# Attention values and row sums in one full-width matmul, with copies out of PSUM, on eight cores

**Profiler page.** The page is one execution under the profiler, slowest core; times in us unless marked ns, Lnnn a source line. Parts: engine busy times, 40 slices in busy tenths (PEclk is TensorE's granted clock), DMA queues, the critical chain, the costliest instruction groups (busy, mean ns, idle before and its releaser), DMA issues.

```text
span 1615.3 us, 20376 instructions; the slowest of 8 cores (1593.6 to 1615.3 us)
## 1 busy us (share of the span) xinstructions
PE 1441.0 (89%) x7424; PEld 587.9 (36%) x7424; DVE 651.5 (40%) x869; ACT 552.3 (34%) x597; POOL 135.5 (8%) x212
## 2 busy tenths in 40 slices
PE   1566987798699999999999899899999999999997
PEld 0222433334244444333333333333333333333332
DVE  5775432242144469765564312432123321233113
ACT  3554012102201324323324344434443444444441
POOL 0000002301210000000001100111001100012000
PEclk8778998999799999999999999999999999999998
DMA  9634548766774455200026412865137731486214
GB/s 249 221 92 130 153 117 258 218 193 195 229 244 151 108 156 146 63 1 1 0 39 95 77 53 82 154 124 85 53 77 152 128 75 40 104 162 111 55 53 117
DMA packets 62303, 192.27 MB, mean 119 GB/s; under 512 B 7040, under 2 KB 7168, under 8 KB 59392
## 3 DMA queue, kind: packets, MB, share of 16 engines
q0 software_dynamic: 28512, 73.41, 25.0%
q1 hardware_dynamic: 33696, 117.56, 23.1%
HBM read 222.40 MB, written 20.97 MB: 151 GB/s over the span
## 4 chain that ended last, share of the span: by engine, by line
PE 67%; DMA 14%; DVE 7%; issue 5%; ACT 4%; POOL 2%; SPq 0%; DVEq 0%; ACTq 0%; POOLq 0%
PE PS L596 14%; PE PS L582 13%; PE PS L501 8%; PE PS L634 8%; PE PS L553 7%; DMA ZI<-w2l 6%; PE PS L489 5%; DMA SC<-fc1s 4%; PE PS L614 4%; PE PS L547 3%; POOL ZO L390 1%; PE PS L528 1%; DVE W1B L813 1%; ACT RR L768 1%; DMA SC<-fc2s 1%
## 5 line engine op out<-in xcount | busy, mean ns | idle before, releaser
L779 ACT ACTIVATE PT<-PS,NBP 128x2048 bf16<-128x2048 f32 x96 | 188.8, 1967 | 257.9 <-PE PS L614 257.9
L489 PE MATMUL PS<-H,W1B 128*128 128x512 bf16 x1024 | 240.6, 397 | 29.7 <-ACT Y L696 12.6
L596 PE MATMUL PS<-H,WR 128*128 128x512 bf16 x1024 | 241.6, 385 | 13.5 <-DVE Y L1008 5.9
L582 PE MATMUL PS<-Y,BR 128*128 128x512 fp8e4 x1024 | 234.8, 380 | 5.6 <-DVE Y L1008 5.6
L501 PE MATMUL PS<-Y,W2B 128*128 128x512 bf16 x1024 | 226.2, 382 | 9.8 <-DVE X L886 9.6
L696 ACT ACTIVATE Y<-PS,CO 128x512 bf16<-128x512 f32 x128 | 86.8, 688 | 352.4 <-PE PS L489 352.4
L489 PEld LDWEIGHTS PS<-H,W1B 128*128 128x128 bf16 x1024 | 102.4, 101 | 160.5 <-issue 53.2
L425 POOL DMA_DIRECT2D WR<-wa x160 | 84.4, 528 | 883.0 <-PE PS L596 855.5
L785 ACT ACTIVATE PT<-PS,NBP 128x1024 bf16<-128x1024 f32 (+3 forms) x128 | 94.7, 790 | 170.0 <-PE PS L614 170.0
L1008 DVE TENSOR_SCALAR Y<-PS,CO 128x512 fp8e4<-128x512 f32 x128 | 95.1, 749 | 135.7 <-PE PS L596 135.7
L501 PEld LDWEIGHTS PS<-Y,W2B 128*128 128x128 bf16 x1024 | 100.3, 99 | 134.0 <-issue 16.9
(11 more groups left out here) (74 smaller groups left out, 972.9 us busy)
## 6 DMA issues: line engine op xcount, KB each, us to landing
WR<-wa POOLq DMA_DIRECT2D x160, 256.0 KB, 4.9
QI<-fc1q SPq DMA_DIRECT2D x32, 512.0 KB, 6.3
SC<-fc1s SPq DMA_DIRECT2D x32, 512.0 KB, 7.7
QI<-fc2q SPq DMA_DIRECT2D x32, 512.0 KB, 5.0
SC<-fc2s SPq DMA_DIRECT2D x32, 512.0 KB, 8.3
ZI<-w2l POOLq DMA_DIRECT2D x8, 2048.0 KB, 14.3
BR<-w SPq DMA_DIRECT2D x32, 512.0 KB, 3.2
X<-x SPq DMA_DIRECT2D x4, 2048.0 KB, 15.8
```

Source lines behind the costliest of these rows:

```text
L489: mm = e.matmul(bank(c, i % 4), c.W1B[:, 1024 * g + 128 * fo:1024 * g + 128 * (fo + 1)], hs(c, s, g, 1), start=(g == 0), stop=(g == NCH - 1))
L582: mm = e.matmul(pb, c.BR[:, 4096 * (b % 2) + 128 * g:4096 * (b % 2) + 128 * (g + 1)], c.Y1[:, W * g:W * (g + 1)], start=(g == 0), stop=(g ...
L596: mm = e.matmul(pb, c.WR[:, 1024 * (a % 4) + 128 * g:1024 * (a % 4) + 128 * (g + 1)], rhs, start=(g == 0), stop=(g == NCH - 1))
L779: e.activation(out=c.PT[:, 2048 * (t % 2):2048 * (t % 2 + 1)], in_=c.PS[:, 0:2048], func=AF.Exp, scale=0.125, bias=c.NBP[:, p:p + 1]).then ...
```

**Timings so far.**

| | before |
|---|---|
| median of 3 runs | 1623.01 us (1613.51 to 1635.83) |
| profiled execution, span of its slowest core | 1615.3 us |
| spans of the eight cores | 1593.6 to 1615.3 us |
| TensorE (PE) busy | 1441.0 us, 89% |
| VectorE (DVE) busy | 651.5 us, 40% |
| ScalarE (ACT) busy | 552.3 us, 34% |
| GpSimd (POOL) busy | 135.5 us, 8% |
| PE busy from 1000 to 1200 us | 191.75 us of 200 |
| PE busy from 1200 to 1400 us | 193.41 us of 200 |
| granted TensorE clock from 1000 to 1400 us | 0.99 |

**Computes.**

```python
xn = _layernorm(x)                          # x: (8, 2048, 1024)
x = x + attn0(xn) + ffn0(xn)                # attn0: softmax over an axis of length 1; ffn0: dequantized, silu
xn = _layernorm(x)
# attn1: 16 heads of 64, causal
dots = jnp.einsum('bhtd,bhsd->bhts', q, k) * hs ** (-0.5)
dots = jnp.where(causal, dots, -jnp.inf)
attn = jax.nn.softmax(dots, axis=-1)
out = jnp.einsum('bhts,bhsd->bhtd', attn, v)
y = out.reshape(Bx, Tx, -1) @ w_proj.T + b_proj
# ffn1: relu, hidden layer and second weight rounded to a 4+3-bit float
x = x + y + ffn1(xn)
```

**Modification.** V is stored in blocks of 192 columns for each key block and head pair: head 0's 64 columns, 64 ones, head 1's 64 columns. A 128-column slice of such a block is the weight of one matmul that gives a head's values on one half of the partitions and its row sums on the other; head 0 uses bank 4 and head 1 bank 5. When a unit is done, VectorE copies the value halves to SBUF (CB), ScalarE takes two logarithms of the sums' halves, and the multiplication reads CB. The next unit's matmuls wait for the copies and the logarithms. The squared norms of both heads come from one matmul with a block-diagonal matrix of ones (OB), and the bound is the maximum over the two halves. To make room, AO holds two token blocks, and WR and BR lie where the weights of Q were, so they are loaded when the last Q matmul is done. Eight pieces of fill work are held until after the last group, and a projection tile follows one other tile where it followed two.

```diff
@@ plan
-        if t - 2 in ends:
-            ready.append(ends[t - 2])
-        upto = PRE + ((t + 1) * (total - PRE)) // n
+        if t - 3 in ends:
+            ready.append(ends[t - 3])
+        upto = PRE + ((t + 1) * (total - PRE - HELD)) // n
-PJ_GAP = 2
+PJ_GAP = 1
+VCUT = 86
+HELD = 8
@@ memory
-    c.AO = at("AO", 16384, BF16, RW)
+    c.WR = at("WR", 4096, BF16, RW)
+    c.BR = at("BR", 8192, FP8, RW + 8 * KB)
+    c.AO = at("AO", 8192, BF16, RW + 16 * KB)
+    c.VB = at("VB", 192 * (128 - VCUT), BF16, RT)
+    c.CB = at("CB", 512, F32, RP + 10 * KB)
-    c.V = at("V", 16384, BF16, RY)
+    c.VA = at("VA", 192 * VCUT, BF16, RY)
+def v_block(c, kb, p):
+    n = 8 * kb + p
+    return (c.VA, 192 * n) if n < VCUT else (c.VB, 192 * (n - VCUT))
+def v_ones(c, kb, p, h):
+    t, o = v_block(c, kb, p)
+    return t[:, o + 64 * h:o + 64 * h + 128]
@@ sync and gpsimd, ahead of the first loads of BR and WR
-    e.wait_ge(c.sLD, ld(7, 9))
+    e.wait_ge(c.sQT, 88)
@@ gpsimd
+    e.wait_ge(c.sLD, ld(7, 9))
+    for t, n in ((c.VA, VCUT), (c.VB, 128 - VCUT)):
+        e.memset(bass.AP(t, 64, [[192 * n, 128], [192, n], [1, 64]]), 1.0).then_inc(c.sVO, 1)
@@ tensor, norm
-        for h in range(2):
-            r = slice(64 * h, 64 * h + 64)
-            mm = e.matmul(bank(c, 4 + 2 * (m % 2) + h), c.ON[r, :], c.SQN[r, o:o + W], start=True, stop=True)
-        mm.then_inc(c.sNT, 1)
+        e.matmul(bank(c, 4 + m % 4), c.OB[:, :], c.SQN[:, o:o + W], start=True, stop=True).then_inc(c.sNT, 1)
@@ tensor, pv
         if k == 0 and u >= 1:
-            e.wait_ge(c.sNM, u)
-        for pb, ones in ((4, False), (5, True)):
-            for b in range(2):
-                for h in range(2):
-                    mm = e.matmul(c.PS[64 * h:64 * h + 64, 512 * pb + lo:512 * pb + W],
-                                  c.ON[:, 64 * h:64 * h + 64] if ones else c.V[:, vo:vo + 64],
-                                  c.PT[:, o + lo:o + 512], ...)
+            e.wait_ge(c.sCP, u)
+            e.wait_ge(c.sLR, 3 * u - 1)
+        for b in range(2):
+            for h in range(2):
+                mm = e.matmul(bank(c, 4 + h, lo, W - lo), v_ones(c, kb, p, h), c.PT[:, o + lo:o + 512], ...)
@@ scalar, recip
-        e.activation(out=c.RR[:, :], in_=bank(c, 5), func=AF.Ln, scale=2.0 ** LN_SHIFT).then_inc(c.sLR, 1)
+        e.activation(out=c.RR[0:64, :], in_=c.PS[64:128, 2048:2560], func=AF.Ln, scale=2.0 ** LN_SHIFT
+                     ).then_inc(c.sLR, 1)
+        e.activation(out=c.RR[64:128, :], in_=c.PS[0:64, 2560:3072], func=AF.Ln, scale=2.0 ** LN_SHIFT
+                     ).then_inc(c.sLR, 1)
@@ vector, norms
-        e.tensor_reduce(out=c.NM[:, o:o + 2], in_=three(c.PS[:, 512 * (4 + 2 * (m % 2)):512 * (6 + 2 * (m % 2))], 2),
-                        axis=AX.X, op=ALU.max).then_inc(c.sNR, 1)
+        e.tensor_reduce(out=c.NM[:, o:o + 1], in_=bank(c, 4 + m % 4), axis=AX.X, op=ALU.max).then_inc(c.sNR, 1)
@@ vector, attention: take_out behind the unit's last group, divide one group later
-                e.tensor_tensor(out=ao, in0=bank(c, 4), in1=c.RR[:, :], op=ALU.mult).then_inc(c.sNM, 1)
+    def take_out(u, t):
+        e.wait_ge(c.sPV, t + 1)
+        if u >= 1:
+            e.wait_ge(c.sNM, u)
+        e.tensor_copy(out=c.CB[0:64, :], in_=c.PS[0:64, 2048:2560])
+        e.tensor_copy(out=c.CB[64:128, :], in_=c.PS[64:128, 2560:3072]).then_inc(c.sCP, 1)
+    def divide(u):
+        s, p = divmod(u, 8)
+        if s >= 2 and p == 0:
+            e.wait_ge(c.sFT, order.index(("pj", s - 2, NCH - 1)) + 1)
+        e.wait_ge(c.sCP, u + 1)
+        e.wait_ge(c.sLR, 3 * u + 3)
+        e.tensor_tensor(out=ao(c, s, p), in0=c.CB[:, :], in1=c.RR[:, :], op=ALU.mult).then_inc(c.sNM, 1)
```

More of the change, by code:

```diff
@@ L36 @@
     "sR0", "sR1", "sR2", "sR3", "sB0", "sB1", "sFT", "sFE",
-    "sSC", "sEX", "sMK", "sPV", "sLR", "sNM",
+    "sVO", "sSC", "sEX", "sMK", "sPV", "sCP", "sLR", "sNM",
     "sXL0", "sXL1", "sXL2", "sXL3", "sXO", "sOU0", "sOU1", "sOU2", "sOU3",
@@ L148, in build_nc @@
     RX, RH, RW, RS, RT, RP, RY = 0, 64 * KB, 96 * KB, 128 * KB, 144 * KB, 160 * KB, 172 * KB
-    SM = 204 * KB
+    SM = 204 * KB + 256
     c.X = at("X", 16384, F32, RX)
@@ L162, in build_nc @@
     c.ZI = at("ZI", 4096, F32, RT)
-    c.WR = at("WR", 4096, BF16, RT)
-    c.BR = at("BR", 8192, FP8, RT + 8 * KB)
+    c.VB = at("VB", 192 * (128 - VCUT), BF16, RT)
     c.LN = at("LN", 3072, F32, RP)
@@ L188, in build_nc @@
     c.BQ = small("BQ", 8, F16, 2)
-    c.NM = small("NM", 128, F32, 4)
-    c.NMR = small("NMR", 32, F32, 4)
-    c.NB = small("NB", 16, F32, 4)
+    c.NM = small("NM", 64, F32, 4)
+    c.NMR = small("NMR", 16, F32, 4)
+    c.NB = small("NB", 8, F32, 4)
+    c.NBX = small("NBX", 8, F32, 4)
     c.NBP = small("NBP", 8, F32, 4)
     c.OM = small("OM", 128, BF16, 2)
-    c.ON = small("ON", 128, BF16, 2)
+    c.OB = small("OB", 128, BF16, 2)
     c.TRI = small("TRI", 128, BF16, 2)
@@ L270, in over, with v_heads, ao @@
     return ap.unsqueeze(1).broadcast_to([128, k, W])
+def v_block(c, kb, p):
+    n = 8 * kb + p
+    return (c.VA, 192 * n) if n < VCUT else (c.VB, 192 * (n - VCUT))
+def v_heads(c, kb, p, n):
+    t, o = v_block(c, kb, p)
+    return bass.AP(t, o, [[t.shape[1], 128], [192, n], [128, 2], [1, 64]])
+def v_ones(c, kb, p, h):
+    t, o = v_block(c, kb, p)
+    return t[:, o + 64 * h:o + 64 * h + 128]
+def ao(c, s, p):
+    o = 1024 * p + W * (s % 2)
+    return c.AO[:, o:o + W]
 def ln_small(c, i, k):
@@ L374, in pool_program @@
     e.memset(c.OM[:, :], 1.0 / D)
-    e.memset(c.ON[:, :], 1.0).then_inc(c.sME, 1)
+    e.memset(c.OB[:, :], 0.0).then_inc(c.sME, 1)
+    e.wait_ge(c.sME, 1)
+    e.memset(c.OB[0:64, 0:64], 1.0).then_inc(c.sME, 1)
+    e.wait_ge(c.sME, 2)
+    e.memset(c.OB[64:128, 64:128], 1.0).then_inc(c.sME, 1)
+    e.wait_ge(c.sME, 3)
     def load_vo(m):
@@ L473, in a0_unit @@
         mt.then_inc(c.sA0, 1)
-    e.wait_ge(c.sME, 1)
+    e.wait_ge(c.sME, 3)
     stats(0)
@@ L520, in norm @@
         e.wait_ge(c.sNS, m + 1)
-        if m >= 2:
-            e.wait_ge(c.sNR, m - 1)
+        if m >= 4:
+            e.wait_ge(c.sNR, m - 3)
         else:
-            e.wait_ge(c.sLD, ld(6 + m, 5))
+            e.wait_ge(c.sLD, ld(6 + m // 2, 5))
         o = sqn(m)
-        for h in range(2):
-            r = slice(64 * h, 64 * h + 64)
-            mm = e.matmul(bank(c, 4 + 2 * (m % 2) + h), c.ON[r, :], c.SQN[r, o:o + W], start=True, stop=True)
-        mm.then_inc(c.sNT, 1)
+        e.matmul(bank(c, 4 + m % 4), c.OB[:, :], c.SQN[:, o:o + W], start=True, stop=True).then_inc(c.sNT, 1)
     for s in range(NS):
@@ L594, in work @@
         for g in range(4 * q, 4 * q + 4):
-            rhs = hs(c, s, g, 1) if kind == "f1" else c.AO[:, 2048 * g + W * s:2048 * g + W * (s + 1)]
+            rhs = hs(c, s, g, 1) if kind == "f1" else ao(c, s, g)
             mm = e.matmul(pb, c.WR[:, 1024 * (a % 4) + 128 * g:1024 * (a % 4) + 128 * (g + 1)],
@@ L624, in pv @@
         if k == 0 and u >= 1:
-            e.wait_ge(c.sNM, u)
-        for pb, ones in ((4, False), (5, True)):
-            for b in range(2):
-                kb = k + b
-                lo = max(0, 128 * (kb - 4 * s))
-                for h in range(2):
-                    vo = 1024 * kb + 128 * p + 64 * h
-                    o = 2048 * (t % 2) + 1024 * b + 512 * h
-                    mm = e.matmul(c.PS[64 * h:64 * h + 64, 512 * pb + lo:512 * pb + W],
-                                  c.ON[:, 64 * h:64 * h + 64] if ones else c.V[:, vo:vo + 64],
-                                  c.PT[:, o + lo:o + 512],
-                                  start=(kb == 0), stop=(kb == 4 * s + 3))
+            e.wait_ge(c.sCP, u)
+            e.wait_ge(c.sLR, 3 * u - 1)
+        for b in range(2):
+            kb = k + b
+            lo = max(0, 128 * (kb - 4 * s))
+            for h in range(2):
+                o = 2048 * (t % 2) + 1024 * b + 512 * h
+                mm = e.matmul(bank(c, 4 + h, lo, W - lo), v_ones(c, kb, p, h), c.PT[:, o + lo:o + 512],
+                              start=(kb == 0), stop=(kb == 4 * s + 3))
         mm.then_inc(c.sPV, 1)
@@ L641, in pe_program @@
         work(x)
+    e.wait_ge(c.sVO, 2)
     for t in range(len(gr)):
@@ L734, in ev_v @@
         e.wait_ge(c.sQT, n + 1)
-        o = 1024 * (4 * s + tt) + 512 * half
-        e.copy(out=c.V[:, o:o + W], in_=bank(c, n % 4)).then_inc(c.sVE, 1)
+        if s == 2:
+            e.wait_ge(c.sLD, ld(7, 9))
+        kb, q = 4 * s + tt, 4 * half
+        cut = min(max(VCUT - 8 * kb - q, 0), 4)
+        for lo, hi in ((0, cut), (cut, 4)):
+            if lo < hi:
+                ins = e.copy(out=v_heads(c, kb, q + lo, hi - lo),
+                             in_=bank(c, n % 4, 128 * lo, 128 * (hi - lo)).rearrange(
+                                 "p (q h d) -> p q h d", h=2, d=64))
+        ins.then_inc(c.sVE, 1)
     def sq_qk(m):
@@ L765, in recip @@
             e.wait_ge(c.sNM, u)
```

(56 more changed lines are left out.)

**Effect.** Change in run time: -3.6%.

| | before | after |
|---|---|---|
| median of 4 runs each | 1628.59 us (1613.51 to 1635.83) | 1565.57 us (1556.96 to 1577.65) |
| ratio to before, 95% interval | | 0.9635 [0.9556, 0.9714]: faster |
| profiled execution, span of its slowest core | 1615.3 us | 1562.3 us |
| TensorE / VectorE / ScalarE busy | 1441.0 / 651.5 / 552.3 us | 1417.0 / 665.6 / 572.7 us |

In some executions the cores of one die show a lower granted clock and the time is longer; the medians include them (1577.65 us is one, among those after), the ratios and their intervals do not, and by its ratio the change took off 3.65%, some 59 us.

A forecast was written before the change was run, and what follows sets the result against it. TensorE was taken to set the time from about 820 us on, so only matmul time and its own waits count. 19 + 12 + 10 + 2 = 43 us off 1623 gave 1580 us, range 1562 to 1604.

The forecast's parts named there:

- Values and sums, 19 us: Attention's value and row-sum matmuls: 0.87 us instead of 0.99 per group of two key blocks, 19 us less over 160 groups.
- The wait for the division, 12 us: Next unit's first matmul in attention waits for copies and logarithms, not the division: saves most of 12.2 us.
- Norms, 10 us: Norm matmuls: 128 half-height ones in 24.8 us become 64 full ones at 0.236 us, 15 us, so 10 us less.
- Held work, 2 us: End of attention: held-back fill work covers TensorE's wait for the last division, 2.5 us, entered as 2 in the sum.
- Added work is off the path: Copies, second logarithm, wider V stores, memsets and later weight loads add no time; vector and scalar engines 40% and 34% busy.
- The way to the other side: Late copies and logarithms idle TensorE 2.5 us in each of 32 units: 80 us more, near 1672 us; slower: 0.08.

**Why the prediction was right, and its sum too small.**

The change shortened the kernel to 0.9635 [0.9556, 0.9714] of its time, by some 59 us. Its main cause is that VectorE no longer stands in front of the division, waiting for a logarithm and an exponential (116.1 us of such waits for 32 divisions before): copying the values out of PSUM and dividing one group later, done alone in the kernel before, cut these waits to 14.0 us and shortened attention from 746.2 to 713.5 us (medians over the cores) and the kernel to 0.9805 [0.9752, 0.9859] of its time.

Forecast were 43 us less, 1580 us and 1562 to 1604; measured were 1565.57 us, inside the range but near its edge. Point by point:

- *Values and sums, 19 us.* Right. The claim was that 64-column pairs already run side by side, so that full-width matmuls save only 0.12 us per group. With the pairs put back alone, attention took 707.0 us instead of 688.4: 18.6 us. Not said was why. Each change between matmuls over the whole array and those over half its columns costs 0.11 to 0.12 us. The pairs need three changes of shape per group (the scores use half the rows) and full-width matmuls two; with fill work moved between the pairs, five changes, the same matmuls took 4.44 us per group instead of 4.22, and 4.10 at full width.
- *The wait for the division, 12 us.* This is the step that failed: only the wait in which TensorE names the division was counted. VectorE works in order: in one place it stood 4.07 us for logarithm and exponential, and the eviction of a finished fill tile, for which TensorE stood 3.61 us, ran only behind the division. TensorE's waits under the names of such evictions are 19.2 us; 13 of them had this cause and were left out, and so was the lower clock that follows such a gap (1.03 us for four score matmuls instead of 0.61, behind those 3.61 us). With copies and late division alone, idle time fell from 31.5 to 6.0 us and busy time by 7.9 us: 32.7 us of the stage in place of 12. With the division put back to the earlier turn and the copies kept, in the kernel after, the stage grew from 688.4 to 733.0 us, so it is the later turn that counts.
- *Norms, 10 us.* 13.1 us by the stretch from the first V matmul to the last norm (197.7 to 184.6 us), in which TensorE is idle for 1.6 and 1.5 us. The term came from busy times, 24.8 us before and 15 expected; busy time after is 24.1 us, since a lone matmul is counted from its start to its end, 0.38 us, though the next one starts 0.21 us behind it. The cadence, 2.15 us for eight projections and a norm before and 1.94 after, gives 64 x 0.21 = 13 us. Two changes of shape for each norm would cost as much, but that was not tried alone.
- *Held work, 2 us.* Right as far as the trace shows: 6.9 us of it moved behind the last group, and the end grew by 4.3 us, so 2.6 us were won.
- *Added work is off the path.* Right: VectorE does 44 us more in attention and ScalarE 20 us, and TensorE's idle time fell.
- *The way to the other side*, 2.5 us of idle time in each of 32 units, did not come: TensorE has 6.4 us of it in all of attention.

In attention the parts add up: 32.7 (copies and late division) + 18.6 (shape) + 6.9 (moved behind it) = 58.2 us, and 57.8 us were measured. With 13.1 us of norms and 2.7 us between norms and scores, which no run separates, and 4.3 us more at the end, the stretches behind layer 0 fell by 69 us. The time fell by less. In the profiled executions that is layer 0, which the change leaves alone: its median over the cores took 6.1 us longer after, and on the slowest core it took 15.5 us longer, where the same 2288 matmuls kept TensorE busy for 520.1 us instead of 501.7 at a granted clock of 0.88 instead of 0.91. The kernel before with copies and late division alone took 624.4 us there in the median, as long as the kernel after (624.7), so the 6.1 us are no cost of the change; why the clock was lower on that core stays open. A sum of 69 us would have forecast 1554 us, below the range on record. That the range held is in part luck: terms put too small and a slower layer 0 offset each other.

**What to carry to other kernels.**

Where an engine works in order, a wait of its own is paid by all that stands behind it: look for the instruction with a long wait ahead of the evictions that TensorE names, and move it one turn later, with a copy if its operands hold a PSUM bank. Price small or half-array matmuls by start-to-start times among their neighbours, not by busy time, and count changes of matmul shape, each 0.11 to 0.12 us here. Compare stage by stage and core by core before explaining a time that is the slowest core's.

**What the runs showed of the hardware.**

- TensorE loses 0.11 to 0.12 us at each change between full-array matmuls and half-column ones, as a run that only added two changes per group showed (4.44 us per group instead of 4.22). For half-row ones the norms fit the same price (2.15 us instead of 1.94 for eight projections and a norm), but no run tried them alone.
- The gap of 3.61 us on TensorE cost more than its length: the granted clock fell to the 1.2 GHz level for a part of what followed (mean 0.64 over 3.5 us). Taking such waits away with the same matmuls gave 7.9 us of busy time back over attention.
- A logarithm of 64 partitions, read from one half of the partitions and written to the other, took 0.59 us on ScalarE, as one of all 128 without a shift did before: the shift cost nothing, and splitting the work by partitions doubled it.
